# Chunk sums and states on TensorE, a router on raw rows, and scores by row blocks of 32

### Which function is being tuned?

```python
# attention, per sequence and head; q = layernorm(x), k = v = ctx
ig, fg = [q, k, v] @ igate + b_i, [q, k, v] @ fgate + b_f
cs = cumsum(log_sigmoid(fg))
log_D = tril(cs_i - cs_j) + ig_j;  m = rowmax(log_D);  D = exp(log_D - m)
C = (q @ k.T / sqrt(32)) * D
h = C / (max(|C.sum(-1)|, exp(-m)) + 1e-6) @ v
x = x + h * rsqrt(mean(h*h) + 1e-6)
# experts
xt = layernorm(x)
probs = softmax(xt @ w_router);  top1 = argmax(probs);  gate = probs[top1]
pos = running count of top1 - 1;  accepted = pos < 80
y = (silu(xt @ w_gate[e]) * (xt @ w_up[e])) @ w_down[e]
out = x + xt + (gate * y if accepted else 0)
```

### What does the change do?

Scores are made by 8 matmuls of 32 rows each from the transposed queries directly, into all four score banks; the copies that spread the queries by head go. TensorE issues the scores of chunk s+1 ahead of the own outputs of chunk s. The carried outputs are added on TensorE by a product with the identity matrix, and the decayed state by a product with diagonal matrices, which ScalarE makes; ScalarE copies both results out of PSUM. The router works on rows that are not normalized, with a router matrix whose column means are taken off; the scale of a row enters at the softmax. Routing goes in five groups (4, 4, 4, 3, 1 chunks) instead of four of 4. The base rows are made by sequence, later, and most are stored behind the loop.

```diff
+    GROUPS = [(0, CH), (CH, 2 * CH), (2 * CH, 3 * CH), (3 * CH, NT - 1), (NT - 1, NT)]
...
@@ sync
-            def spread_queries(n):
...
-                for h in range(HG):
-                    r = slice(h * HD, (h + 1) * HD)
-                    sp.dma_start(qm[r, n % 2, :, h, :], qT[r, :, chunk(n)]).then_inc(qm_in[n % 2], 16)
...
-                if n >= 7:
-                    store_base(n - 7)
+                if n >= NT - 3:
+                    store_base(n - NT + 3)
...
@@ scalar
+            def diagonals(f):
+
+                act.wait_ge(chdec_ready, f + 1)
+                for i in range(f * HB * G, (f + 1) * HB * G):
+                    for k in range(2):
+                        last = nc.scalar.activation(dg[:, 2 * i + k, :], ident, ACT.Copy, scale=chdec[:, i, k:k + 1])
+                last.then_inc(dg_ready, 1)
+
+            def copy_state(n):
+                k = n_state(n)
+                act.wait_ge(state_done, k)
...
+                nc.scalar.copy(state[:, k % 2].rearrange("p g w -> p (g w)"),
+                               pstate[:, 0:G * HG * H1]).then_inc(state_ready, 1)
+
+            def copy_outputs(n):
+                act.wait_ge(own_done, n + 1)
...
+                nc.scalar.copy(hs[:, n % 4].rearrange("p h d -> p (h d)"), own).then_inc(hs_ready, 1)
...
-            def norm_x1(n):
...
+            def exp_logits(q):
+                act.wait_ge(lexp_in, q + 1)
+                a, z = GROUPS[q]
+                act.wait_ge(rstd_ready, unit_of(z - 1) + 1)
+                for n in range(a, z):
+                    last = nc.scalar.activation(lwork[:, q % 2, 1, n - a], lwork[:, q % 2, 0, n - a], ACT.Exp,
+                                                scale=rowsX[:, n, D + 1:D + 2])
+                last.then_inc(lexp_ready, 1)
...
             for s in range(NT):
...
+                copy_outputs(s)
+                if s % 2 == 0 and s >= 2:
+                    squares((s - 2) // 2)
+                if s + 1 < NT and (s + 1) % CH < CH - 1:
+                    copy_state(s + 1)
+                if s + 2 < NT:
+                    decay_of(s + 2)
...
@@ tensor
             def scores(n):
 
-                pe.wait_ge(qm_in[n % 2], 16 * HG * (n // 2 + 1))
-                if n >= 2:
-                    pe.wait_ge(c_ready, n - 1)
+                if n == 0:
+                    pe.wait_ge(qk_copied, NT)
+                else:
+                    pe.wait_ge(c_ready, n)
                 for g in range(G):
-                    last = nc.tensor.matmul(pq[:, 2 * (n % 2) + g, :], kT[:, g, chunk(n)],
-                                            qm[:, n % 2, g].rearrange("p h i -> p (h i)"), start=True, stop=True)
+                    for t in range(HG):
+                        r = slice(t * HD, (t + 1) * HD)
+                        last = nc.tensor.matmul(pq[:, t, g * P:(g + 1) * P], kT[r, g, chunk(n)], qT[r, g, chunk(n)],
+                                                start=True, stop=True)
                 last.then_inc(scores_done, 1)
...
+            def own_outputs(n):
...
+                if more:
+                    pe.wait_ge(carried_ready, n_state(n - 1))
+                    nc.tensor.matmul(own, ident, carried[:].rearrange("p h d -> p (h d)"), start=True, stop=False)
...
             def state_sum(n):
...
+                for h in range(NH):
+                    g, t = divmod(h, HG)
+                    o_ = pstate[t * HD:(t + 1) * HD, h * H1:(h + 1) * H1]
+                    last = nc.tensor.matmul(o_, ctxN[:, n, h * HD:(h + 1) * HD], vp[:, k % 2, h, :],
+                                            start=True, stop=(c == 0))
+                    if c > 0:
+                        last = nc.tensor.matmul(o_, dg[:, 2 * (b * G + g) + c - 1, t * HD:(t + 1) * HD],
+                                                state[:, (k - 1) % 2, g, t * H1:(t + 1) * H1],
+                                                start=False, stop=True)
                 last.then_inc(state_done, 1)
...
+            state_sum(0)
             for s in range(NT):
-                if s >= 1:
-                    scores(s)
...
+                if s + 1 < NT:
+                    scores(s + 1)
+                own_outputs(s)
+                if s + 1 < NT:
+                    if (s + 1) % CH < CH - 1:
+                        state_sum(s + 1)
+                    early_outputs(s + 1)
+                if s % 2 == 1 and s >= 5:
+                    router((s - 5) // 2)
...
@@ vector
-            def combine(n):
+            def carry(n):
...
+                dve.wait_ge(early_done, k)
+                if n >= 2:
+                    dve.wait_ge(own_done, n)
+                V.tensor_tensor(carried[:], early.rearrange("p (h d) -> p h d", h=NH), w,
+                                ALU.mult).then_inc(carried_ready, 1)
...
-            def update_state(n):
...
             for s in range(NT):
                 decay_scores(s)
...
+                if s + 2 < NT and (s + 2) % CH < CH - 1:
+                    scaled_values(s + 2)
+                if s % 2 == 0 and s >= 2:
+                    total((s - 2) // 2)
+                if s in (8, 12):
+                    choose((s - 8) // CH)
+                    norm_coefs((s - 8) // CH)
+                if s + 1 < NT and (s + 1) % CH > 0:
+                    carry(s + 1)
                 if s % 2 == 0 and s >= 2:
                     normalizer((s - 2) // 2)
...
                 if s % 2 == 1 and s >= 3:
                     residual((s - 3) // 2)
+                    if s < NT - 1:
+                        statistics((s - 3) // 2)
+                if s in (9, 13):
+                    place((s - 9) // CH)
+                    gate_of((s - 9) // CH)
+                    count_group((s - 9) // CH)
...
-            choose(B - 2)
-            gate_of(B - 2)
-            place(B - 2)
-            choose(B - 1)
-            gate_of(B - 1)
-            place(B - 1)
+            total(PAIRS + 1)
+            residual(PAIRS)
             normalizer(PAIRS + 1)
+            choose(2)
             residual(PAIRS + 1)
+            place(2)
+            gate_of(2)
+            count_group(2)
+            statistics(PAIRS - 1)
+            statistics(PAIRS)
+            statistics(PAIRS + 1)
+            choose(3)
+            place(3)
+            count_group(3)
+            choose(4)
+            place(4)
+            gate_of(3)
+            gate_of(4)
```

More of the change, by code:

```diff
@@ L61, in build @@
     NSLOT = 16
-    LAG = 5
-    CHOSEN = LAG + CH + 1
+    GROUPS = [(0, CH), (CH, 2 * CH), (2 * CH, 3 * CH), (3 * CH, NT - 1), (NT - 1, NT)]
+    GOT = [q for q, (a, z) in enumerate(GROUPS) for _ in range(a, z)]
     xbuf = nc.dram_tensor("xbuf", [SLOTS, ROW], F32).ap()
@@ L316, in store_m @@
                     r = b % HB * NH
-                    sp.dma_start(mrows[b].rearrange("c (h i) -> h c i", h=NH),
-                                 neg_row[r:r + NH, :].rearrange("h (c i) -> h c i", c=CH)).then_inc(m_in[b], 16)
+                    for g in range(G):
+                        sp.dma_start(mrows[b].rearrange("c (t g i) -> g t c i", g=G, i=P)[g],
+                                     neg_row[r + g * HG:r + (g + 1) * HG, :].rearrange("h (c i) -> h c i", c=CH)
+                                     ).then_inc(m_in[b], 16)
             def load_m(n):
                 b, c = divmod(n, CH)
-                sp.wait_ge(m_in[b], 16)
+                sp.wait_ge(m_in[b], 16 * G)
                 if n == 4:
@@ L355, in _ @@
                 load_expert(e)
-            for n in range(NT - 7, NT):
-                if n == NT - 5:
+            for n in range(3, NT):
+                if n == 7:
                     sp.wait_ge(own_done, NT)
@@ L416, in _, with scatter_rows @@
             mask_m(2)
-            def scatter_rows(b):
-                pool.wait_ge(slot_ready, b + 1)
-                if b == 0:
+            def scatter_rows(n):
+                q = GOT[n]
+                pool.wait_ge(slot_ready, q + 1)
+                pool.wait_ge(gate_ready, q + 1)
+                pool.wait_ge(rstd_ready, unit_of(n) + 1)
+                if n == 0:
                     pool.wait_ge(init_out, 16)
                     pool.wait_ge(idset, 1)
[L424 to L428, removed]
+                nc.gpsimd.indirect_dma_start(
+                    out=xbuf, out_offset=bass.IndirectOffsetOnAxis(ap=slot[:, n:n + 1], axis=0),
+                    in_=rowsX[:, n, :], in_offset=None, bounds_check=SLOTS - 1,
+                    oob_is_err=False).then_inc(rows_out, 16)
             def head_scale(u):
@@ L445, in _ @@
                     mask_m(s + 3)
-                elif s >= NT - 2:
-                    scatter_rows(s - NT + 2)
+                if s % 2 == 0 and s >= 4:
+                    row_scale((s - 4) // 2)
+                if s >= 10:
+                    scatter_rows(s - 10)
                 if s % 2 == 0 and s >= 2:
                     head_scale((s - 2) // 2)
[L451 to L455, removed]
```

(178 more changed lines are left out.)

326 lines of the change are left out of this document (122 added, 204 removed).

### Where does the old version spend its time?

The page is one execution under the profiler, slowest core; times in us unless marked ns, Lnnn a source line. Parts: engine busy times, 40 slices in busy tenths (PEclk is TensorE's granted clock), DMA queues, the critical chain, the costliest instruction groups (busy, mean ns, idle before and its releaser), DMA issues.

```text
span 257.3 us, 7564 instructions
## 1 busy us (share of the span) xinstructions
PE 197.8 (77%) x2868; PEld 155.2 (60%) x2868; DVE 171.2 (67%) x496; ACT 105.6 (41%) x285; POOL 126.0 (49%) x129
## 2 busy tenths in 40 slices
PE   0999785861977595588487284989999999999990
PEld 0899762531645373455255163978888888888860
DVE  3675756599988897999989976025655556455540
ACT  1236558955484979394954344201010110101100
POOL 7131006125253628362468826633666766667652
PEclk9999999795699997999889755799999999999996
DMA  7970069779978898432282894477999999610010
GB/s 202 329 221 24 0 188 359 246 230 310 267 250 276 271 295 267 137 96 73 58 276 103 264 382 175 140 169 191 308 349 329 366 296 390 185 37 26 25 30 18
DMA packets 37732, 52.46 MB, mean 204 GB/s; under 512 B 6435, under 2 KB 22314, under 8 KB 37696
## 3 DMA queue, kind: packets, MB, share of 16 engines
q1 hardware_dynamic: 35392, 47.86, 59.7%
q0 software_dynamic: 2304, 4.12, 4.8%
HBM read 40.92 MB, written 9.58 MB: 196 GB/s over the span
## 4 chain that ended last, share of the span: by engine, by line
PE 47%; DVE 22%; DMA 9%; issue 5%; SPq 5%; POOL 5%; ACT 5%; POOLq 1%; DVEq 0%; ACTq 0%
PE pq L861 16%; PE pq L870 12%; DMA decay<-mrows 7%; PE pown L654 4%; POOL small L433 3%; PE pstate L879 3%; PE pq L710 2%; SPq L307 2%; DVE decay L1046 2%; PE pq L695 2%; ACT decay L539 2%; DVE st L1143 2%; DMA rowsX<-in_x_dram 2%; DVE rowsX L1139 1%; DVE hs L1135 1%
## 5 line engine op out<-in xcount | busy, mean ns | idle before, releaser
L472 POOL DMA_INDIRECT out_dram<-qkT x32 | 29.2, 912 | 28.5 <-DVE qkT L1287 27.6
L409 POOL TENSOR_SCALAR_AFFINE_SELECT decay<-decay 128x1024 f32<-128x1024 f32 x16 | 18.3, 1141 | 46.7 <-DMA decay<-mrows 46.5
L641 ACT ACTIVATE qkT<-pq 128x160 f32<-128x160 f32 x32 | 9.7, 304 | 75.6 <-PE pq L861 71.3
L539 ACT ACTIVATE decay<-decay,tok 128x128 f32<-128x128 f32 x128 | 39.0, 387 | 1.6 <-POOL decay L409 1.6
L710 PE MATMUL pq<-qm,qkT 128*128 128x512 f32 x64 | 36.2, 695 | 1.1 <-DMA qm<-qkT 1.1
L433 POOL TENSOR_TENSOR small<-small,cst 128x16 f32<-128x16 f32 (+1 forms) x9 | 24.3, 2701 | 15.1 <-DVE small L1084 15.0
L861 PE MATMUL pq<-qkT,W 128*64 128x80 f32 x704 | 29.3, 236 | 0.0
L1278 DVE TENSOR_TENSOR qkT<-pq,qkT 128x160 f32<-128x160 f32 x32 | 10.4, 325 | 25.0 <-ACT qkT L641 25.0
L861 PEld LDWEIGHTS pq<-qkT,W 128*64 128x64 f32 x704 | 25.8, 138 | 1.8
L464 POOL TENSOR_TENSOR qkT<-qkT 80x256 f32<-80x256 f32 x32 | 23.7, 740 | 5.9 <-DVE qkT L1264 5.4
L870 PE MATMUL pq<-W,qkT 128*80 128x256 f32 x88 | 24.0, 395 | 0.0
(11 more groups left out here) (154 smaller groups left out, 414.1 us busy)
## 6 DMA issues: line engine op xcount, KB each, us to landing
decay<-mrows SPq DMA_DIRECT2D x16, 512.0 KB, 5.9
W<-in_L_ffn_w_gate_dram SPq DMA_DIRECT2D x22, 256.0 KB, 3.6
W<-in_L_ffn_w_up_dram SPq DMA_DIRECT2D x22, 256.0 KB, 4.2
W<-in_L_ffn_w_down_dram SPq DMA_DIRECT2D x22, 256.0 KB, 5.4
xbuf<-xinit SPq DMA_DIRECT2D x1, 2600.0 KB, 12.7
qkT<-xbuf SPq DMA_DIRECT2D x7, 325.0 KB, 6.5
qm<-qkT SPq DMA_DIRECT2D x64, 32.0 KB, 3.8
out_dram<-base SPq DMA_DIRECT2D x16, 128.0 KB, 3.5
```

The source lines that it names most:

```text
L409: nc.gpsimd.affine_select(out=v, in_=v, compare_op=ALU.is_ge, fill=NEG, base=0, pattern=[[0, NH], [1, P]], channel_multiplier=-1).then_inc ...
L472: nc.gpsimd.indirect_dma_start(out=out_rows, out_offset=bass.IndirectOffsetOnAxis(ap=erow[0:C, d % NR, D + 3:D + 4].bitcast(U32), axis=0), ...
L539: last = nc.scalar.activation(v, v, ACT.Exp, bias=tok[:, f, c, r0 + h:r0 + h + 1])
```

### How long did it take before?

| quantity | value |
|---|---|
| median of three runs | 259.91 us (259.54 to 260.4) |
| profiled execution, its own time | 259.07 us |
| its span in the profile | 257.3 us |
| first decay product (VectorE, L1046) starts | 41.78 us |
| last of the chunk steps and routing ends (VectorE, L1195) | 159.76 us |
| first transposes of the experts on TensorE (L845) | 171.38 us |
| busy over the span | PE 197.8, DVE 171.2, ACT 105.6, POOL 126.0 us |
| scores (L710), 4 instructions a chunk | 695 ns each |

### What happened to the run time?

The edit cost 9.8% of the run time.

The changed kernel takes 285.4 us (median of 4 runs, 283.81 to 286.24) beside 259.73 us of the kernel before in the same rounds: a ratio of 1.098, interval 1.092 to 1.103. That is 25.7 us slower, outside the forecast range. Ratios compare only executions in the faster of two states that the kernels show, so they are not always the quotient of the medians beside them. The profiled execution took 285.67 us with a span of 283.7 us, 26.4 us more than the span before.

What follows compares the result with a forecast made beforehand. VectorE was taken to bound the chunk loop, 78 us becoming 55 + 16 + 3 = 74. With about 2 us lost ahead of the loop and 1 gained behind it, the gain was 3 us: 257 us, range 249 to 266.

Steps and rivals of the forecast that it cites:

- the forecast had 16: Loop over the chunks: VectorE waits about 2 us for the carried product in eight of eleven steps, 16 us.
- a forecast of 15: Loop, 68 to 146 us: VectorE's 70.0 busy us lose 4.7, 7 and about 3 us; about 55 remain.
- Step 1 that failed: Loop: early and own products, identity product, scores and state sum on TensorE take together 2.8 us after the decay product.
- its way to the slower side: Loop: TensorE's clock falls, the 2 us wait becomes 3 in a dozen steps, base rows hold ScalarE: 266 us; slower 0.38.
- the 0.88 of one stretch: TensorE's granted clock in the kernel before, from 123 to 146 us, cited for a clock that falls with less work.
- Step 2 that failed: Loop: scores by row blocks counted as 0.6 of the 2.8 us; work, waits and transfers summed as 55 + 16 + 3.
- Step 3 that failed: Loop, 68 to 146 us: VectorE's other 8 us hold waits for decay rows, whose transfers share the query copies' queue.
- 3 us for transfers and placing: Loop: allowance of 3 us on top of 55 us of VectorE work and 16 us of waiting.
- a gain of 4: Loop, 68 to 146 us: 55 + 16 + 3 = 74 instead of 78 us, 4 us gained.
- 2 had been allowed: Ahead of the loop: the eight diagonal matrices and two more stores cost about 2 us.
- a gain of 1 us: Behind the loop: raw rows and smaller groups save about 1 us, with four scatters still following the last placement.
- its rival: The slower case: falling TensorE clock, longer waits, and base rows mostly stored behind the loop holding ScalarE: 266 us; slower 0.38.

### Why was the prediction wrong?

It forecast 257 us, a gain of 3; the kernel took 285.4 us, a loss of 25.7. The main cause: the sums moved to TensorE make VectorE wait in most steps for the carried product of the next chunk, which stands behind TensorE's other pieces, and the new scores make these pieces run at a low clock. In the eleven steps from the fifth to the sixteenth decay product (VectorE's multiplication of scores and decay matrix, once a step) that wait came to 27.8 us, where the forecast had 16 and the work saved was 14.1.

**What held.** VectorE was relieved: in the eleven steps its work fell from 62.3 to 48.2 us, 14.1 us for a forecast of 15 over a slightly longer stretch. The forecast that it would then stand waiting for the carried product of the next chunk held too, and so did the pieces it would wait behind: scores, identity product, own outputs, state sum, early product (the carried product before VectorE scales it).

**Step 1 that failed: those pieces at full clock.** The forecast put them at 2.8 us, from rows at the higher clock and estimates. In the changed kernel one such turn took 5.1 us; with extra matmuls that only keep TensorE busy it took 3.2 us, the granted clock of the eleven steps rose from 0.69 to 0.97, the wait fell from 27.8 to 16.6 us, and the kernel took 276.5 us, 8.9 less, although it did more. The forecast named a falling clock as its way to the slower side but priced it at 1 us in a dozen steps and ended at 266; by its own figures a dozen times 1 us on top of 257 is 269, outside its range. It treated the 0.88 of one stretch as the thing to watch, when the score matmuls that the change took away (4 of 695 ns in a chunk) were TensorE's largest group in the loop: 23.6 of its 49.6 busy us in the eleven steps, where the row blocks took 10.8 of 56.4. The score change made alone in the kernel before took the clock from 0.95 to 0.75. The Trainium skill says on this, in "TensorE: Matmul & The Clock Gate", Part 1, What's actually happening, that "the default state is throttled, and activity releases the throttle". The trace agrees: the clock went from 0.69 to 0.97 with products that nobody reads.

**Step 2 that failed: the parts were added up as if they were independent.** The forecast counted the score part as a piece of 0.6 us in the wait and as query copies that no longer hold up transfers, not as something that changes the price of the other pieces. The score part alone, in the kernel before, took 259.0 us (ratio 1.000, 0.995 to 1.005): its low clock was free, because VectorE was busy for 64.3 of 68.6 us and TensorE's work lay beside it. Sums, state, router and groups without the score part took 267.0 us (1.028). Both took 285.4 us (1.098). So about 18 of the 25.7 us, the larger part of the loss, exist only where both meet: the moved sums put TensorE's pieces between one decay product and the next, and the score part makes them run at the low clock. In the eleven steps both parts took 85.6 us and the change without its score part 74.6, 11.0 less; the extra matmuls alone, with the score part in place, brought 9.8 us of that back. Scores themselves became cheap, 0.73 us at full clock against 1.88 us, and that bought nothing. The score part also lets the scores start only when the decay product has read the four banks. The Trainium skill says under "TensorEngine Tiling (Array Packing)", Gotcha 1: PSUM Pressure, that different row tiles write to different banks. Here they took all four score banks for one chunk, where two chunks had shared them, and TensorE waited 24.9 us for VectorE to read them in the eleven steps. That this wait costs time of its own is not shown: with the extra matmuls it was 12.5 us, and without the score part TensorE waited 11.8 us for the same decay product ahead of the carried and own outputs.

**Step 3 that failed: what VectorE's idle time was.** The forecast took 8 idle us of VectorE in the kernel before as waits for the decay rows and allowed only 3 us for transfers and placing after the change. In the eleven steps of that kernel the trace lists 3.7 us of waits of VectorE (3.5 for GpSimd's powers, 0.2 for scores), none of them for the decay rows; the rest of its 7.3 idle us are gaps between 173 instructions. In the change VectorE's idle time beside the wait for the carried product was 9.6 us (37.4 - 27.8): 3.5 in one wait for the decay factors of the last two sequences, which TensorE makes behind the same pieces, 4.0 in waits for GpSimd and ScalarE, and 2 in gaps. With the extra matmuls, at a clock of 0.97, the wait for the carried product came to 16.6 us, close to the 16 of the forecast, but the rest of the idle time to 10.7. That is why even then the eleven steps took 75.8 us, 6.2 more than before, where a gain of 4 had been summed.

**The smaller terms.** Ahead of the first decay product 0.5 us was lost, where 2 had been allowed. The first four steps, for which the sum had no term, lost 5.2 us; without the score part they lost 1.6. Behind the loop the forecast had a gain of 1 us, and with eight buffers for the base rows it came to 2.0; with the two buffers of the change it was a loss of 4.7, since nine stores of base rows were queued ahead of the loads of the experts' rows. The forecast mentioned the base rows only in its rival.

**The other explanation.** That what costs is the order, the two engines taking turns whatever the clock is, is half right: moving the scaling of the carried product to the end of VectorE's step, with the clock still at 0.73, gave 275.3 us, 10.1 less. But with that, the extra matmuls and the eight buffers at once the kernel took 269.2 us, and its loop 106.5 us, hardly less than with either of the first two (107.5 and 108.9). They shorten the same wait, the one for the carried product. Of the 18 us, the 11 that fall in the eleven steps come back almost wholly with the clock. How the rest, most of it in the first four steps and behind the loop, divides between the low clock and the banks that one chunk holds alone stays open: the extra products stand in the chain themselves there, and a kernel with row blocks and two sets of banks wasn't tried. Nor was the loss of the moved sums alone, 8 us, taken apart.

### What carries over to other kernels?

Before work is moved from the bounding engine to another, list the pieces that will stand between two passes of the bounding engine, and price them at the clock that will be left, not at the one in today's rows; a change that shortens dense matmuls may lengthen all the others. A part that measures as free (here 259.0 us alone) may be free only because another engine bounds the loop, so try it again together with the part that takes that load away. And when an engine is busy for 62 of 70 us, read what the other 8 wait for before counting them as time to win: here about half were gaps between instructions, the rest waits of another kind, and the new order added waits of its own.

### What did the runs show of the hardware that had not been expected?

Added matmuls made a kernel faster: 150 more instructions of TensorE in the loop, and 276.5 for 285.4 us. The clock stayed low for long stretches in which TensorE was far from idle: in the eleven steps it was busy for 56 of 86 us by the profile and was granted 0.69, while the extra products brought it to 59 of 76 us and 0.97. So its busy time in a profile didn't tell which clock it would be granted: that was 0.69 at a busy share of 66% in those eleven steps, but 0.75 at 56% in the first four steps of the kernel before (14.93 of 26.77 us), and 0.90 at 77% without the score part (57.52 of 74.60 us), but 0.95 at 71% in the kernel before (49.55 of 69.62 us).
